# Moving the final wait for all stores from SyncE to GpSimd in a kernel of projected pairwise products

## The diff under test

SyncE no longer waits for the stores and ends behind its three DMA issues. GpSimd waits for the same count of the same semaphore, behind its copy that doubles A.

```diff
@@ sync_program @@
             sp.dma_start(inputs_sb[:, 0:IN_HEAD], head[:, :]).then_inc(head_loaded, 16)
             sp.dma_start(inputs_sb[:, IN_HEAD:IN_MIDDLE], middle[:, :]).then_inc(middle_loaded, 16)
             sp.dma_start(inputs_sb[:, IN_MIDDLE:], far[:, :]).then_inc(far_loaded, 16)
-            sp.wait_ge(stored, 16 * len(PIECES))
@@ gpsimd_program @@
             nc.gpsimd.tensor_copy(
                 a_twice[:, :, :, :],
                 once.to_broadcast([P, PAIRS - DOUBLED, 2, ROWS])).then_inc(a_doubled, 1)
+            pool.wait_ge(stored, 16 * len(PIECES))
```

## The computation

```python
proj = jnp.einsum('bfe,fde->bfd', inputs_A, W)
p = proj[:, :, None, :] * inputs_B[:, None, :, :]
return p.reshape(B_, F_ * F_, E_)
```

## Where the time went without the edit

| what | value |
|---|---|
| time, median of 3 runs | 57.8 us (57.76 to 58.01) |
| time of the profiled execution | 58.13 us |
| its span on the slowest core | 56.8 us |
| spans of the 8 cores | 54.8 to 56.8 us |
| granted TensorE clock | 1.000 on every core |
| VectorE busy | 35.5 us (62%) |
| TensorE busy | 6.8 us (12%) |
| GpSimd busy | 1.7 us (3%) |
| moved by DMA | 18.35 MB, of it 16.78 MB stores |

### Profiler output for the unedited kernel

One profiled execution on the slowest core, in us unless ns is written; L12 is line 12 of the kernel. 1 busy time (PEld: TensorE's weight loads), 2 busy tenths in 40 slices (PEclk: granted clock), 3 DMA queues, 4 the chain that ended last, 5 costly groups with the idle time before them and its releaser, 6 DMA issues.

```text
span 56.8 us, 218 instructions; the slowest of 8 cores (54.8 to 56.8 us)
## 1 busy us (share of the span) xinstructions
PE 6.8 (12%) x80; PEld 6.2 (11%) x80; DVE 35.5 (62%) x18; POOL 1.7 (3%) x5
## 2 busy tenths in 40 slices
PE   0002060399940000000000000000000000000000
PEld 0001050399930000000000000000000000000000
DVE  0006379999999999999999999999930000000000
POOL 1000003600000000000000000000000000000000
DMA  0599798779999999999999999999999999999991
GB/s 0 132 240 219 231 378 349 291 334 409 404 346 346 358 363 352 346 358 346 340 334 363 346 375 358 363 352 311 352 352 346 375 334 352 369 346 358 358 386 46
DMA packets 3024, 18.35 MB, mean 323 GB/s; under 512 B 336, under 2 KB 336, under 8 KB 1104
## 3 DMA queue, kind: packets, MB, share of 16 engines
q10 hardware_dynamic: 2592, 16.78, 82.7%
q1 hardware_dynamic: 432, 1.57, 10.8%
HBM read 1.57 MB, written 16.78 MB: 323 GB/s over the span
## 4 chain that ended last, share of the span: by engine, by line
DVE 60%; DMA 11%; SPq 1%; issue 0%
DVE products_sb L129 60%; DMA inputs_sb<-middle 11%; SPq L76 1%
## 5 line engine op out<-in xcount | busy, mean ns | idle before, releaser
L129 DVE TENSOR_TENSOR products_sb<-ps_proj,inputs_sb 128x2048 f32<-128x2048 f32 (+2 forms) x18 | 35.5, 2043 | 6.2 <-PE ps_proj L100 4.8
L116 PE MATMUL ps_proj<-inputs_sb,a_twice 64*128 64x64 f32 x48 | 5.4, 419 | 2.5 <-POOL a_twice L90 2.5
L116 PEld LDWEIGHTS ps_proj<-inputs_sb,a_twice 64*128 64x128 f32 x48 | 5.2, 328 | 2.7 <-POOL a_twice L90 2.7
L100 PE MATMUL ps_proj<-inputs_sb 64*64 64x64 f32 x32 | 1.4, 325 | 7.0 <-DMA inputs_sb<-head 4.2
L100 PEld LDWEIGHTS ps_proj<-inputs_sb 64*64 64x64 f32 x32 | 1.0, 213 | 7.2 <-DMA inputs_sb<-head 4.2
L90 POOL COPY a_twice<-inputs_sb 128x1536 f32<-128x1536 f32 x1 | 1.5, 1462 | 8.9 <-DMA inputs_sb<-far 8.9
L161 POOL MEMSET const-float32-0.0<- 128x1 f32 x1 | 0.1, 98 | 0.2 <-issue 0.2
L161 POOL MEMSET const-bfloat16-1.0<- 128x1 bf16 x1 | 0.1, 101 | 0.0
L161 POOL MEMSET const-uint8-127<- 128x1 uint8 x1 | 0.1, 101 | 0.0
L161 POOL MEMSET const-float32-1.0<- 128x1 f32 x1 | 0.1, 98 | 0.0
## 6 DMA issues: line engine op xcount, KB each, us to landing
products<-products_sb ACTq DMA_DIRECT2D x15, 1024.0 KB, 10.0
inputs_sb<-far SPq DMA_DIRECT2D x1, 768.0 KB, 7.7
products<-products_sb ACTq DMA_DIRECT2D x2, 256.0 KB, 4.4
products<-products_sb ACTq DMA_DIRECT2D x1, 512.0 KB, 3.2
inputs_sb<-middle SPq DMA_DIRECT2D x1, 448.0 KB, 6.3
inputs_sb<-head SPq DMA_DIRECT2D x1, 320.0 KB, 3.4
```

What stands on the lines that cost most here:

```text
L100: last = nc.tensor.matmul(ps_proj[half * ROWS:(half + 1) * ROWS, q, h, k * E:(k + 1) * E], aw[rows, 0:ROWS], aw[rows, ROWS:AW], start=True ...
L116: last = nc.tensor.matmul(ps_proj[:, q, h, k * E:(k + 1) * E], a_twice[rows, j - DOUBLED, :, :].rearrange("p o r -> p (o r)"), aw_sb[rows, ...
L129: nc.vector.tensor_tensor(products[:, a:z].rearrange("p (h g e) -> p h g e", h=2, e=E), proj.to_broadcast(shape), b.to_broadcast(shape), A ...
```

## A guess before measuring

The prediction took store traffic to bound the end of the span. Moving the wait from SyncE to GpSimd exchanged 17 ns for 17 ns, so 57.8 + 0 = 57.8 us, range 57.4 to 58.3.

## Measured

| | before | after |
|---|---|---|
| time, median of 20 runs each | 57.88 us (57.46 to 58.47) | 58.34 us (58.0 to 58.76) |
| profiled execution | 58.13 us | 58.22 us |
| its longest span | 56.8 us | 56.3 us |
| time outside its longest span | 58.13 - 56.8 = 1.33 us | 58.22 - 56.3 = 1.92 us |

The account below looks back on a forecast made before the run.

Parts of the forecast that it names:

- Stores set the end of the span: At the end of the body, DMA engines stay full until the last packets land before 56.8 us; the waiting engine only reads the outcome.
- Nothing in the body changes: GpSimd's copy (9.39 to 10.85 us) and the stores stay as they were; GpSimd then idles about 45 us, nothing queues behind its wait.
- The exchange is 0 ns, the sum is 57.8 us: At the final wait, GpSimd's 17 ns semaphore instruction replaces SyncE's 17 ns, 17 - 17 = 0 ns, leaving 57.8 us.
- The way to slower: At the program's end, GpSimd leaves by steps costing more than SyncE's, two of 0.18 us giving about 58.2 us; chance 0.22.
- The way to faster: At the program's end, the others may wait for GpSimd anyway, as the start may show; tenths of a us at most; chance 0.17.

## Afterwards

### Why the prediction was wrong

The forecast was no change, 57.8 us with a range of 57.4 to 58.3 us. The measured time is 58.34 us, slower by 0.93% (interval 0.72 to 1.14%).

**The main cause.** The execution's time is longer than its longest span (from the first to the last instruction that the profile shows). This excess, the time outside the span, depends here on which engine is held until the last store. With all stores awaited by SyncE the time was 1.31 us above the longest span (35 runs, 1.27 to 1.38); awaited by GpSimd it was 1.86 us (20 runs, 1.81 to 1.92). The difference, 0.55 us, agrees with the loss of 0.54 us (0.42 to 0.66) that the ratio gives. The 35 and the 20 runs were not made side by side, but beside runs of the kernel before a kernel in which SyncE kept its wait and GpSimd waited too had the whole loss (ratio 1.0097, 1.88 us above the longest span). When GpSimd waited for all stores but the last, and so came free 1.7 us ahead of SyncE on the slowest core, the loss was gone (ratio 0.9993, 1.29 us). So the loss comes from GpSimd being held to the end, and not from SyncE being free.

**Stores set the end of the span: right.** The DMA share was 1.01 from 50 to 54 us before and after, and the longest span was 56.5 us in the median with either kernel. The forecast had the DMA engines full until the last packets land just before the wait ends. In the traces they run empty earlier: the share is 0.00 from 56.25 us on before and from 55.75 us on after, about 0.5 us ahead of the wait's end at 56.8 and 56.3 us. This stretch lies inside the span and is equal in both within the 0.25 us of the windows read, so it is no part of the loss.

**Nothing in the body changes: right.** GpSimd is idle for 46 us (10.85 to 56.8 us) rather than the forecast's 45, which changes nothing. The copy took 1.46 us in both, and the wait's own row 17 ns on either engine. With both engines waiting for the same stores, both were released at 56.4 us, so GpSimd sees the semaphore no later. With the copy moved to VectorE the time outside the span was still 1.87 us, so what stands ahead of the wait doesn't matter.

**"The exchange is 0 ns, the sum is 57.8 us": this step failed.** It put the exchange of the two engines at the end equal to the exchange of two rows of 17 ns. The prediction had seen that 1.33 us lay outside the span and that the last engine may matter there, but entered nothing for it in the sum; the term was +0.55 us.

**The way to slower: right in kind, too small in size and in chance.** It priced GpSimd's exit at two steps of 0.18 us, from a drain of 188 ns at the start, which made 58.2 us, with a chance of 0.22. Measured were 0.55 us. No run or row ties the drain at the start to the exit, so that size was a guess made from the longest control row of GpSimd at the start. What the prediction lacked was a second time-to-span difference for any kernel that ends on another engine; the trace before alone couldn't give one.

**The way to faster: wrong.** It read from the start, where GpSimd's semaphore instructions stand ahead of SyncE's first issue, that the others may wait for GpSimd at the end as well, so that ending there would save a step. The profile names TensorE's queue, not GpSimd, as what released SyncE at the start (a wait of 0.7 us). With the same wait on each of the five engines in turn, GpSimd was the dearest, so there was nothing to save.

**What stays open.** No row lies behind the last wait, so the runs give how much longer one engine's exit is than another's, and not what it does. The times outside the span with SyncE, VectorE, ScalarE and TensorE last (1.31, 1.39, 1.47 and 1.57 us) are 0.08 to 0.10 us apart, and GpSimd's lies a further 0.29 us on. Whether that is GpSimd's place in an order or slower work of its own was not separated. The Trainium skill, page "Runtime: NRT & Kernel Launch", section "The ~15µs preamble/postamble breakdown", says that the runtime adds a barrier over all engines and a reset of semaphores by each engine behind the kernel's own instructions, and gives about 44 ns for one hop of the barrier at the start. No run here shows these steps, nor whether they lie within the measured time. An estimate from that page's figure makes a step of 0.08 to 0.10 us about two such hops, which would fit engines standing one behind the other in a barrier; GpSimd's further 0.29 us would not be one more step of that size. This is argued and not shown.

### What to carry to other kernels

In a kernel like this one, give the final wait for the stores to SyncE, or to VectorE or ScalarE, whose extra 0.08 and 0.16 us did not show in the ratios, and let GpSimd and TensorE run out early; a lead of 1.7 us hid GpSimd's exit completely. When a change touches what ends last, compare the time less the longest span, not only the rows: over the 20 runs of the changed kernel it varied by 0.11 us (1.81 to 1.92) while the times varied by 0.76 us (58.0 to 58.76), so that even four runs told 1.88 us from 1.31 us. In this kernel of 58 us the choice of the last engine was worth up to 1%. As an estimate, the same 0.55 us would be 0.1% of a kernel of 550 us; no run of a longer kernel was made.

### What the runs showed of the hardware that was not expected

The time of an execution less its longest span, by the engine that waits for the last store (8 cores, same kernel otherwise). It holds both ends of the program; the start has the same instructions in all of these kernels.

| engine held to the end | us outside the span | lowest to highest | runs |
|---|---|---|---|
| SyncE | 1.31 | 1.27 to 1.38 | 35 |
| VectorE | 1.39 | 1.35 to 1.47 | 10 |
| ScalarE | 1.47 | 1.40 to 1.53 | 10 |
| TensorE | 1.57 | 1.52 to 1.62 | 10 |
| GpSimd | 1.86 | 1.81 to 1.92 | 20 |
| SyncE and GpSimd | 1.88 | 1.86 to 1.90 | 4 |

The ranges of SyncE, TensorE and GpSimd keep apart from one another, with or without a copy ahead of GpSimd's wait (1.87 us without); those of SyncE and VectorE, and of VectorE and ScalarE, overlap, and only their medians differ. SyncE and GpSimd held together cost what GpSimd's exit alone costs, not a sum.
